# Softmax sums of the last head chunk inverted from PSUM, reciprocals and expert split moved, in a fused three-layer kernel

## Chip, cores and metric

One core of a Trainium2 chip runs the whole kernel. The metric is device microseconds (us) of one execution, as the median of several runs. TensorE is called PE below, VectorE DVE, ScalarE ACT, GpSimd POOL and SyncE SP.

## The reference

Three layers with residuals on `x` of 2 x 512 x 512, each behind a layer norm: cross-attention to 8192 context rows, a causal 16-head attention with low-rank projections, and a mixture of 16 experts whose queries, keys and values feed one more attention.

```python
x = x + _L0_xattn_ref(_layernorm(x), ctx_1024, ctx_1024, mask, ...)
# second layer: 16 heads of 32, causal
scores = jnp.where(causal, jnp.einsum('bqhd,bkhd->bhqk', Q, K) / math.sqrt(D_K), -jnp.inf)
attn = jax.nn.softmax(scores, axis=-1)
out = jnp.einsum('bhqk,bkhd->bqhd', attn, V).reshape(Bx, Sx, 512) @ W_o
# third layer: gate, then experts
logits = xn @ sn - jax.nn.sigmoid(gates)          # 16 experts
gated = jax.nn.relu(logits)                       # top 2 where no expert is on
w = jax.nn.softmax(masked, axis=-1)
q = moe_proj(q_proj)                              # sum over e of w[n,e] * (x @ p[e]); k and v alike
o = softmax(q k^T / sqrt(h)) v
out = einsum('enh,ehc->nc', w * o, o_proj)
```

The change touches the end of the second layer and the start of the third.

## The kernel before

Everything concerned is in `attention_and_experts`. Each engine has its own program, written out by hand, and works through it in order; semaphores carry the waits. There are `NT` = 8 tiles of 128 rows (four for each of the two batches), `DC` = 4 chunks of 128 columns, `NH` = 16 heads, four heads to a chunk, and `NS` = 16 products `s` of probabilities and values: eight pairs of heads times two batches, so that chunk c is made of s = 4c to 4c+3.

**The head loop.** For k = 0 to 17 PE computes the scores of head k in six units (L1139, L1142), the row maxima's scores of head k+2 (L1121), turns the maxima of head k+1 (L1128), and multiplies probabilities with values for s = k-2 (L1162). DVE reduces the maxima (L1507) and splits their turned row (`max_low`, L1513); POOL then sends that row by DMA into row 96 and 97 of the head's `qk` operand (`max_rows`, L973); PE's first unit of that head waits for this DMA (`max_in`). SP sends each head's queries and keys into `qk` (`load`, L926), four heads ahead. ACT makes the probabilities (L1364), copies the unnormalised output to `oT`, an alias of `acc` (`outputs`, L1374), and copies the softmax sums, which PE puts beside it, to `hb`, named `head_sum_rows` (`sums`, L1381).

**The reciprocals.** POOL sends two rows of `hb` for each s to `head_sums` (L1011), and DVE inverts a whole chunk at once, 32 partitions of 128 columns (`invert`, L1537): chunk 0 in its pass over head 9, chunk 1 in that over head 13, chunks 2 and 3 after the last maxima. SP writes the inverses to DRAM (L939) and reads them back, each row broadcast to 32 partitions (L944), into an idle quarter of `oT`: this is `spread`. For chunk 0 it stands behind the load of head 11, for chunk 1 behind the last load. It also waits until POOL is done with the chunk before. POOL multiplies and splits the result in two halves of float32r (`normalise`, L1016 to L1018, one batch of a chunk at a time), at k = 9, 10, 13 and 14, between `sums` of one head and `max_rows` of the next, and at the end for chunks 2 and 3.

**The output projection.** `output(t, chunks)` multiplies the halves with Wo (L1235), 3 matmuls for each tile and chunk. The first six tiles do chunks 0 to 2, then the same six do chunk 3; each waits by `o_split` for its batch's half. Tiles 6 and 7 follow. DVE adds the result to `x` (`add_out`) and the third layer norm follows tile by tile; PE turns the normed tiles (L1245), multiplies with the gate matrix (`logits`, L1252, L1254), and between these does the first tiles of expert 0 (`expert`, L1266).

**The gate and the experts.** After `logits(7)` DVE computes the gate's weights `w` in some 30 small operations (L1587 to L1619). PE's tiles of expert 0 fill the eight PSUM banks; the next tile needs a bank that DVE has emptied with `w` (L1630). POOL splits each expert's weights into halves (L1043, L1045, L1046, L1048), two experts in flight: the split of expert 2 overwrites expert 0's halves and waits until PE has done all tiles of expert 0:

```python
pool.wait_ge(raw_in[j], r * 64)
pool.wait_ge(y_ready, r * U + (j * NT - NT))
```

From there on PE runs the experts, then the last attention, to the end.

Of the kernel before, what the change touches and what calls it, by code (L numbers as in the profile page):

```python
# [779 lines left out]
def attention_and_experts(nc, T, io):  # L780
# [15 lines left out]
    YBANK = (3, 4, 5, 0, 1, 6, 7, 2)  # L796
    EARLY = 6

    GROUPS = [(which, c, half) for c in range(DC) for half in range(2) for which in range(2)]
# [6 lines left out]
    with ExitStack() as ctx:  # L806
# [75 lines left out]
        sums_in, inv_ready, spread_in = [m.sem(f"sums_in{i}") for i in range(2)], m.sem("inv_ready"), m.sem("spread_in")  # L882
        inv_out, inv_rows = m.sem("inv_out"), nc.dram_tensor("inv_rows", (P, P), F32).ap()
        eps_set, scale3_ready = m.sem("eps_set"), m.sem("scale3_ready")
# [30 lines left out]
        with nc.Block() as block:  # L915

            @block.sync
            def _(sp):
# [27 lines left out]
                for h in range(NH):  # L946
                    load(h)
                    if h == 11:
                        spread(0)
                for c in range(1, DC - 1):  # L950
                    spread(c)
                sp.wait_ge(pv_ready, NS)
                spread(DC - 1)
                qkv = [io[n].rearrange("e (c p) h -> e p c h", p=P) for n in ("qp", "kp", "vp")]
# [12 lines left out]
            def _(pool):  # L967
# [45 lines left out]
                def normalise(c, b):  # L1013
# [5 lines left out]
                                       ALU.subtract).then_inc(o_split, 1)  # L1019

                max_rows(0)
                for k in range(1, NH + 3):
                    if k < NH:
                        max_rows(k)
                    if k >= 3:
                        sums(k - 3)
                    if k in (9, 10, 13, 14):
                        normalise((k - 9) // 4, (k - 9) % 4)
                    if k >= NH + 1:
                        normalise(2, k - NH - 1)  # L1030
                normalise(3, 0)
                normalise(3, 1)

                with pool.Fori(1, E // 2 + 1) as r:
                    for j in range(2):
                        e = r * 2 + (j - 2)
                        if j == 1:
                            pool.wait_ge(out_ready, NT)
                        pool.wait_ge(raw_in[j], r * 64)
                        pool.wait_ge(y_ready, r * U + (j * NT - NT))  # L1040
                        apart(pool, T["waited"])
                        raw_j = raw[j][:].rearrange("p c n h -> p c (n h)")
                        pool.tensor_copy(whi[j], raw_j).then_inc(split[j], 1)  # L1043
                        pool.wait_ge(split[j], r * 4 + 1)
                        pool.tensor_tensor(wlo[j], raw_j, whi[j].bitcast(F32), ALU.subtract).then_inc(split[j], 1)  # L1045
                        pool.tensor_copy(T["ohi"][:, bass.ds(e, 1)], oraw[:].unsqueeze(1)).then_inc(split[j], 1)  # L1046
                        pool.wait_ge(split[j], r * 4 + 3)
                        pool.tensor_tensor(T["olo"][:, bass.ds(e, 1)], oraw[:].unsqueeze(1),  # L1048
                                           T["ohi"][:, bass.ds(e, 1)].bitcast(F32), ALU.subtract).then_inc(split[j], 1)

            @block.tensor
            def _(pe):
# [92 lines left out]
                def value(pair, b, tiles):  # L1145

                    s = pair * B + b
                    if 0 in tiles:
# [4 lines left out]
                        if s >= 2:  # L1153
                            pe.wait_ge(o_copied, s - 1)
                            pe.wait_ge(l_copied, s - 1)
                    v0, l0 = 2 * (pair % 2), 2 - 2 * (pair % 2)
# [71 lines left out]
                def output(t, chunks):  # L1228
# [3 lines left out]
                    for d in chunks:  # L1232
                        pe.wait_ge(o_split, B * d + t // QT + 1)
                        for k, (a, b) in enumerate(halves):
# [42 lines left out]
                pe.wait_ge(p_ready, NH * NU)  # L1277
                for t in range(EARLY):
                    if OUT[t] == COLSQ:
                        pe.wait_ge(colsq_copied, 2)  # L1280
                    output(t, range(DC - 1))
                for t in range(EARLY):
                    output(t, (DC - 1,))
                pe.wait_ge(sim_split, 2)
                output(6, range(DC))
                pe.wait_ge(o_copied, NS)
                pe.wait_ge(l_copied, NS)
                turn(0)
# [24 lines left out]
                pe.wait_ge(x2_ready, 8)  # L1313
                expert(1, 4)
                logits(7).then_inc(logits_ready, 1)
                pe.wait_ge(lo_ready, NT)
                expert(1, 5)
                expert(1, 6)
# [8 lines left out]
            def _(act):  # L1327
# [97 lines left out]
                for k in range(NH + 2):  # L1425
                    for u in range(NU if k < NH else 0):
# [3 lines left out]
                        if u == 2 and k >= 2:  # L1430
                            outputs(k - 2)
                        if u == 3 and k >= 2:
                            sums(k - 2)
                    if k == NH:
                        act.activation(primed[:, 0:1], varp[:, NT - 1:NT], ACT.Sqrt).then_inc(colsq_copied, 1)
                    if k >= NH:
                        outputs(k - 2)
                        sums(k - 2)
                act.wait_ge(colsq_ready, 1)
# [20 lines left out]
            def _(dve):  # L1460
# [78 lines left out]
                for h in range(2, NH):  # L1539
# [3 lines left out]
                    for t in range(2, NT):  # L1543
                        row_max(h, t)
                        if t == 2 and h in (9, 13):
                            invert((h - 9) // 4)
                max_low(NH - 1)
                invert(2)
                invert(3)

# [363 lines left out]
```

## Time and profile before

| | us |
|---|---|
| median of 3 runs | 913.84 (912.9 to 916.19) |
| profiled execution, its own time | 913.21 |
| its span | 911.3 |
| PE busy | 854.2 (94%) |
| DVE busy | 452.8 (50%) |
| POOL busy | 297.5 (33%) |
| ACT busy | 243.9 (27%) |

The mean granted clock of PE over the span is 0.981 of full speed. The page says for each engine how long it was busy; what an engine waited for, and how long, is in the view of waits; the timeline gives each instruction with its start and length; the view by stretches gives busy time and PE's granted clock in stretches one chooses. Lines are those of the kernel before; the changed kernel has the same code 1 line higher or some 10 to 20 lines lower.

### The profile page before, as it was taken

The numbers are of one execution on the slowest core, as the hardware profiler recorded it, in microseconds if no ns is written. First come the engines' busy times: TensorE is split into PE (matmuls) and PEld (weight loads), VectorE is DVE, ScalarE is ACT, GpSimd is POOL, SyncE is SP. The second block draws the span as 40 slices with busy tenths as digits, with TensorE's granted clock in tenths as the row PEclk, the third lists the DMA queues.
The fourth block names the chain that finished last, engine by engine and source line by source line (L and its number), as shares of the span: only waits on it lengthen the run. The fifth ranks groups of instructions, "written<-read, shape, count | busy, mean of one in ns | idle before, by whom it ended". The sixth has DMA issues, their size and how long they took to land. (4 is left out here: it accounts for less than half of the span.)

```text
span 911.3 us, 13399 instructions
## 1 busy us (share of the span) xinstructions
PE 854.2 (94%) x4707; PEld 712.9 (78%) x4707; DVE 452.8 (50%) x992; ACT 243.9 (27%) x520; POOL 297.5 (33%) x260
## 2 busy tenths in 40 slices
PE   6888999999998997997889959999999999899997
PEld 5667888888886765564547959999999999777885
DVE  5945444444445757675504672222222222267777
ACT  3333232323231375554551600000000000143221
POOL 0009732233203111325546323353443533012333
PEclk9999999999999999998989979999999999999999
DMA  8223211111100135554303311113112110000001
GB/s 340 87 104 105 72 46 47 58 46 58 46 0 3 47 75 121 105 123 106 85 26 105 93 47 45 48 46 92 46 57 81 46 58 0 1 1 0 24 24 47
DMA packets 49675, 58.29 MB, mean 64 GB/s; under 512 B 5080, under 2 KB 33760, under 8 KB 49120
## 3 DMA queue, kind: packets, MB, share of 16 engines
q1 hardware_dynamic: 47584, 57.53, 21.5%
q8 instruction: 25, 0.41, 0.2%
q0 software_dynamic: 2048, 0.20, 0.2%
q14 instruction: 18, 0.15, 0.0%
HBM read 42.77 MB, written 2.16 MB: 49 GB/s over the span
## 5 line engine op out<-in xcount | busy, mean ns | idle before, releaser
L1625 DVE SCALAR_TENSOR_TENSOR acc<-ps,w,acc 128x384 f32<-128x384 f32 x120 | 74.2, 618 | 174.7 <-PE ps L1266 174.7
L1266 PE MATMUL ps<-Wv_hi,head_qkT 128*128 128x384 f32 x512 | 131.7, 339 | 9.3 <-DVE acc L1630 9.3
L1266 PE MATMUL ps<-expert_hi,head_qkT 128*128 128x384 f32 x512 | 130.6, 336 | 0.0
L1266 PEld LDWEIGHTS ps<-Wv_hi,head_qkT 128*128 128x128 f32 x512 | 93.6, 190 | 9.6 <-issue 9.6
L1266 PEld LDWEIGHTS ps<-expert_hi,head_qkT 128*128 128x128 f32 x512 | 92.2, 188 | 0.0
L1266 PE MATMUL ps<-Wv_lo,head_qkT 128*128 128x384 f32 x256 | 86.6, 338 | 0.0
L1266 PE MATMUL ps<-expert_lo,head_qkT 128*128 128x384 f32 x256 | 85.6, 334 | 0.0
L1507 DVE CUSTOM_DVE_ANT_0 ps<-ps,tri 128x128 f32<-128x128 f32 (+3 forms) x128 | 62.6, 504 | 34.1 <-PE ps L1121 33.8
L1842 DVE SCALAR_TENSOR_TENSOR x<-ps,w,x 128x512 f32<-128x512 f32 x96 | 68.2, 749 | 19.6 <-PE ps L1747 19.6
L1757 ACT COPY qkT<-ps 128x512 f32<-128x512 f32 x4 | 2.2, 594 | 255.1 <-PE ps L1698 255.1
L539 ACT ACTIVATE probs<-probs,shift 128x512 f32<-128x512 f32 x32 | 23.2, 724 | 141.4 <-DVE shift L728 141.4
L434 PE MATMUL ps<-ctx_hi,probsT_hi 128*128 128x512 f32 x128 | 52.6, 411 | 3.7 <-issue 2.9
L1747 PE MATMUL ps<-O_hi,y_outT_hi 128*128 128x512 f32 x128 | 53.5, 418 | 2.0 <-ACT aside L1785 0.8
L1121 PE MATMUL ps<-qk 96*128 96x128 f32 (+3 forms) x128 | 47.7, 380 | 4.9 <-DVE head_max L1507 4.2
L413 PE MATMUL ps<-ctxT_hi,g_hi 128*128 128x512 f32 x128 | 50.6, 395 | 1.6 <-DVE ctxT_lo L714 1.6
L413 PE MATMUL ps<-ctxT_hi,g_lo 128*128 128x512 f32 x128 | 51.0, 399 | 0.0
L1747 PE MATMUL ps<-O_lo,y_outT_hi 128*128 128x512 f32 x128 | 50.5, 395 | 0.0
L1139 PE MATMUL ps<-qk 98*128 98x512 f32 (+3 forms) x128 | 40.4, 361 | 10.7 <-DMA qk<-max_row_lo 9.8
L1747 PE MATMUL ps<-O_hi,y_outT_lo 128*128 128x512 f32 x128 | 50.4, 394 | 0.0
L434 PE MATMUL ps<-ctx_lo,probsT_hi 128*128 128x512 f32 x128 | 50.4, 394 | 0.0
L413 PE MATMUL ps<-ctxT_lo,g_hi 128*128 128x512 f32 x128 | 50.4, 393 | 0.0
L724 DVE CUSTOM_DVE_ANT_0 probs<-ps,mask_bias 128x512 f32<-128x512 f32 x32 | 22.1, 691 | 56.6 <-PE ps L413 55.5
(308 smaller groups left out, 1902.6 us busy)
## 6 DMA issues: line engine op xcount, KB each, us to landing
qk<-head_qkT SPq DMA_DIRECT2D x48, 256.0 KB, 4.4
ctx_raw<-in_ctx_dram SPq DMA_DIRECT2D x10, 1024.0 KB, 5.0
expert_raw<-in_qp_dram SPq DMA_DIRECT2D x16, 256.0 KB, 2.9
expert_raw<-in_kp_dram SPq DMA_DIRECT2D x16, 256.0 KB, 3.8
expert_raw<-in_vp_dram SPq DMA_DIRECT2D x16, 256.0 KB, 4.1
expert_out_raw<-in_op_dram SPq DMA_DIRECT2D x16, 256.0 KB, 2.7
x<-in_x_dram SPq DMA_DIRECT2D x2, 1024.0 KB, 11.4
mask_rows_a<-in_mask_dram SPq DMA_DIRECT2D x2, 1024.0 KB, 14.1
```

The source lines that it names most:

```text
L413: ins = pe.matmul(ps[:, SCORE + u % 2], a[:, d, tile(u)], b[:, s, d], start=n == 0, stop=n == 3 * DC - 1)
L434: ins = pe.matmul(ps[:, PV + u % 2], a[:, u % 2, k * P:(k + 1) * P], b[:, s, k], start=n == 0, stop=n == 3 * KC - 1)
L539: act.activation(p[:, u % 2], p[:, u % 2], ACT.Exp, bias=shift[:, u, bass.ds(r, 1)], scale=1.0, accum_out=rsum[:, u, bass.ds(r, 1)]).then_ ...
L724: dve.tensor_tensor_reduce(out=p[:, u % 2], in0=ps[:, SCORE + u % 2], in1=bias[:, u % QT], scale=1.0, scalar=LOWEST, op0=ALU.add, op1=ALU.max,
L1121: pe.matmul(ps[:, ROW + t % 2, 0:(q + 1) * P], qk3[j][0:3 * DK, 0, t * P:(t + 1) * P], qk3[j][0:3 * DK, 1, b * S:b * S + (q + 1) * P], sta ...
L1139: pe.matmul(ps[:, UNIT + g, col:col + wide], qk3[j][:, 1, k0:k0 + P], qk3[j][:, 0, k0:k0 + wide], start=col == 0, stop=False, skip_group_c ...
L1266: ins = pe.matmul(ps[:, YBANK[t], 0:Q3], a[:, d, tile(t)], b[j][:, d], start=i == 0, stop=i == 3 * DC - 1)
L1507: dve.tensor_tensor_reduce(out=ps[:, ROW + t % 2, 0:n], in0=ps[:, ROW + t % 2, 0:n], in1=tri[:, S - n:S], scale=1.0, scalar=LOWEST, op0=AL ...
L1625: dve.scalar_tensor_tensor(out=y[:, t], in0=ps[:, YBANK[t], 0:Q3], scalar=w[:, t, bass.ds(r * 2 + (j - 2), 1)], in1=y[:, t], op0=ALU.mult, ...
L1747: ins = pe.matmul(ps[:, UNIT + n % 3], a[:, t], b[:, e], start=i == 0, stop=i == 2)
L1757: act.copy(qkT[:, which, b * S:(b + 1) * S], ps[:, UNIT + which]).then_inc(qk_copied, 1)
L1842: dve.scalar_tensor_tensor(out=x[:, t], in0=ps[:, UNIT + n % 3], scalar=w[:, t, e:e + 1], in1=x[:, t], op0=ALU.mult, op1=ALU.add).then_inc ...
```

## The change

Five edits. The reciprocals of chunks 0 and 1 are taken one head earlier on DVE, their `spread` stands behind the loads of heads 10 and 14, and POOL normalises these chunks one head later. The sums of the last chunk (s = 12 to 15) are no longer copied by ACT, sent by POOL, inverted as rows and spread by SP: DVE inverts them where they stand in PSUM, 64 partitions of 512 columns for each s, into `hb` at the partitions where POOL needs them (`invert_pair`), and POOL normalises each s by itself (`normalise_pair`). The output projection finishes the first batch (tiles 0 to 3) before it begins tiles 4 and 5. POOL's split of an expert waits until DVE has added the tiles of the expert two before, not until PE has computed them. And `logits(7)` stands ahead of `expert(1, 4)`, where it stood behind it.

```diff
+    LAST = NS - NS // DC
...
                 for h in range(NH):
                     load(h)
-                    if h == 11:
-                        spread(0)
-                for c in range(1, DC - 1):
-                    spread(c)
+                    if h in (10, 14):
+                        spread((h - 10) // 4)
+                spread(2)
                 sp.wait_ge(pv_ready, NS)
-                spread(DC - 1)
...
+                def normalise_pair(s):
+                    pair, b = divmod(s, B)
+                    c, at = pair // 2, slice(2 * (pair % 2) * DK, (2 * (pair % 2) + 2) * DK)
+                    pool.wait_ge(o_split, 2 * (DC - 1) + s - LAST)
+                    pool.wait_ge(o_copied, s + 1)
+                    pool.wait_ge(late_inv, s - LAST + 1)
+                    link(pool.tensor_tensor(oT[at, c, side(b)], oT[at, c, side(b)], hb[at, s % 2], ALU.mult))
+                    link(pool.tensor_copy(oThi[at, c, side(b)], oT[at, c, side(b)]))
+                    pool.tensor_tensor(oTlo[at, c, side(b)], oT[at, c, side(b)], oThi[at, c, side(b)].bitcast(F32),
+                                       ALU.subtract).then_inc(o_split, 1)
...
-                for k in range(1, NH + 3):
-                    if k < NH:
-                        max_rows(k)
-                    if k >= 3:
+                for k in range(1, NH):
+                    max_rows(k)
+                    if 3 <= k < LAST + 3:
                         sums(k - 3)
-                    if k in (9, 10, 13, 14):
-                        normalise((k - 9) // 4, (k - 9) % 4)
-                    if k >= NH + 1:
-                        normalise(2, k - NH - 1)
-                normalise(3, 0)
-                normalise(3, 1)
+                    if k in (10, 11, 14, 15):
+                        normalise((k - 10) // 4, (k - 10) % 4)
+                normalise(2, 0)
+                normalise(2, 1)
+                for s in range(LAST, NS):
+                    normalise_pair(s)
+                pool.wait_ge(o_split, 2 * (DC - 1) + NS - LAST)
...
-                        pool.wait_ge(y_ready, r * U + (j * NT - NT))
+                        pool.wait_ge(y_added, r * U + (j * NT - NT))
...
-                            pe.wait_ge(l_copied, s - 1)
+                            pe.wait_ge(l_copied, min(s - 1, LAST))
+                        if s >= LAST + 2:
+                            pe.wait_ge(late_inv, s - 1 - LAST)
...
-                        pe.wait_ge(o_split, B * d + t // QT + 1)
+                        pe.wait_ge(o_split, B * d + t // QT + (3 if d == DC - 1 else 1))
...
-                for t in range(EARLY):
-                    if OUT[t] == COLSQ:
-                        pe.wait_ge(colsq_copied, 2)
-                    output(t, range(DC - 1))
-                for t in range(EARLY):
-                    output(t, (DC - 1,))
+                for some in (range(QT), range(QT, EARLY)):
+                    for t in some:
+                        if OUT[t] == COLSQ:
+                            pe.wait_ge(colsq_copied, 2)
+                        output(t, range(DC - 1))
+                    for t in some:
+                        output(t, (DC - 1,))
...
                 pe.wait_ge(x2_ready, 8)
-                expert(1, 4)
                 logits(7).then_inc(logits_ready, 1)
                 pe.wait_ge(lo_ready, NT)
+                expert(1, 4)
...
-                        if u == 3 and k >= 2:
+                        if u == 3 and 2 <= k < LAST + 2:
                             sums(k - 2)
...
-                        if t == 2 and h in (9, 13):
-                            invert((h - 9) // 4)
+                        if t == 2 and h in (8, 12):
+                            invert((h - 8) // 4)
+                def invert_pair(s):
+                    pair = s // B
+                    v0, l0 = 2 * (pair % 2) * DK, (2 - 2 * (pair % 2)) * DK
+                    dve.wait_ge(pv_ready, s + 1)
+                    dve.reciprocal(hb[v0:v0 + 2 * DK, s % 2], ps[l0:l0 + 2 * DK, PV + s % 2]).then_inc(late_inv, 1)
...
                 invert(2)
-                invert(3)
+                for s in range(LAST, NS):
+                    invert_pair(s)
```

POOL's queue in the head loop, around the first normalising of chunk 0 (`qk_1` and `qk_2` are the operands of heads 9 and 10, so the rows show which head's maxima are sent). Before:

```order
L1011 DMA head_sums<-head_sum_rows 4x1x128 x2
L973 DMA qk_1<-max_row_hi 1x8x128
L973 DMA qk_1<-max_row_lo 1x8x128
L1011 DMA head_sums<-head_sum_rows 4x1x128 x2
L1016 TENSOR_TENSOR acc<-acc 128x512
L1017 CAST head_qkT<-acc 128x512
L1018 TENSOR_TENSOR head_qkT<-acc,head_qkT 128x512
L973 DMA qk_2<-max_row_hi 1x8x128
L973 DMA qk_2<-max_row_lo 1x8x128
```

In the changed kernel:

```order
L1010 DMA head_sums<-head_sum_rows 4x1x128 x2
L972 DMA qk_2<-max_row_hi 1x8x128
L972 DMA qk_2<-max_row_lo 1x8x128
L1010 DMA head_sums<-head_sum_rows 4x1x128 x2
L1015 TENSOR_TENSOR acc<-acc 128x512
L1016 CAST head_qkT<-acc 128x512
L1017 TENSOR_TENSOR head_qkT<-acc,head_qkT 128x512
L972 DMA qk_3<-max_row_hi 1x8x128
L972 DMA qk_3<-max_row_lo 1x8x128
```

The three normalising instructions moved from ahead of head 10's maxima to behind them and behind the next sums; they now stand ahead of head 11's maxima (`qk_3`).

POOL's queue after the last head's maxima. Before (the three instructions of the second batch and of chunk 3 follow, nine more):

```order
L973 DMA qk_3<-max_row_hi 1x8x128
L973 DMA qk_3<-max_row_lo 1x8x128
L1011 DMA head_sums<-head_sum_rows 4x1x128 x6
L1016 TENSOR_TENSOR acc<-acc 128x512
L1017 CAST head_qkT<-acc 128x512
L1018 TENSOR_TENSOR head_qkT<-acc,head_qkT 128x512
L1011 DMA head_sums<-head_sum_rows 4x1x128 x2
```

In the changed kernel (three triples of 128 partitions stand in a row, the last of them shown, then four of 64 partitions, the first shown):

```order
L1015 TENSOR_TENSOR acc<-acc 128x512
L1016 CAST head_qkT<-acc 128x512
L1017 TENSOR_TENSOR head_qkT<-acc,head_qkT 128x512
L1026 TENSOR_TENSOR acc<-acc,head_sum_rows 64x512
L1027 CAST head_qkT<-acc 64x512
L1028 TENSOR_TENSOR head_qkT<-acc,head_qkT 64x512
```

The sums' transfers between and ahead of the triples are gone, and the last chunk has four triples of half the partitions where it had two.

SP's queue in the head loop (`qk_2` is the load of head 10 in the second row before and the first row after). Before:

```order
L926 DMA qk_1<-head_qkT 32x2x1024 x3
L926 DMA qk_2<-head_qkT 32x2x1024 x3
L926 DMA qk_3<-head_qkT 32x2x1024 x3
L939 DMA inv_rows<-head_sums_inv 32x128
L944 DMA acc<-inv_rows 32x1024 x4
L926 DMA qk_0<-head_qkT 32x2x1024 x3
L926 DMA qk_1<-head_qkT 32x2x1024 x3
```

In the changed kernel:

```order
L927 DMA qk_2<-head_qkT 32x2x1024 x3
L940 DMA inv_rows<-head_sums_inv 32x128
L945 DMA acc<-inv_rows 32x1024 x4
L927 DMA qk_3<-head_qkT 32x2x1024 x3
L927 DMA qk_0<-head_qkT 32x2x1024 x3
L927 DMA qk_1<-head_qkT 32x2x1024 x3
```

The write of the inverses and their four broadcasts moved from behind the load of head 11 to ahead of it.

## Rows read from the trace of the kernel before

**Rows 1.** View of waits, PE: waited for, us in total, times, longest.

```profile
PE ps L1139 <- DMA qk<-max_row_lo: 9.8, 5, 4.5
PE ps L1266 <- DVE acc L1630: 9.3, 1, 9.3
```

**Rows 2.** View by stretches: start:end, length, busy (instructions) PE to POOL, PEclk, DMA.

```profile
404.31:410.90 6.59, 6.54 (x56) 4.05 (x56) 4.48 (x18) 3.89 (x10) 2.06 (x4) 1.00 0.58 125
...
417.64:422.19 4.55, 0.01 (x1) 0.00 (x1) 0.81 (x3) 0.65 (x2) 4.39 (x8) 0.69 0.72 153
...
430.37:438.27 7.90, 6.88 (x56) 3.99 (x54) 6.03 (x21) 5.23 (x12) 2.94 (x6) 1.00 0.51 103
...
451.37:454.22 2.85, 0.00 (x0) 0.00 (x1) 0.79 (x3) 0.63 (x2) 2.84 (x6) 0.87 0.04 7
...
462.23:467.85 5.62, 5.13 (x46) 2.82 (x47) 0.00 (x0) 3.74 (x8) 1.03 (x2) 1.00 0.01 1
467.85:472.40 4.55, 4.55 (x66) 2.04 (x65) 0.00 (x0) 4.13 (x8) 1.04 (x3) 1.00 0.02 5
...
538.50:542.00 3.50, 3.32 (x10) 3.35 (x11) 3.50 (x8) 0.00 (x0) 0.00 (x0) 0.50 0.87 263
```

**Rows 3.** The same view, with the wait of PE inside the output projection.

```profile
474.85:476.81 1.96, 0.00 (x0) 0.00 (x0) 0.00 (x0) 0.00 (x0) 1.88 (x3) 1.00 0.00 0
...
478.80:480.90 2.10, 2.10 (x7) 1.62 (x6) 1.99 (x2) 0.00 (x0) 1.96 (x3) 0.52 0.00 0
```

**Rows 4.** Timeline of POOL: start, length, engine, line, operation, count, idle before.

```profile
411.22 1.03 POOL L1011 DMA_DIRECT2D head_sums<-head_sum_rows  x2 [3.47 <-ACT head_sum_rows L1381]
...
417.81 0.57 POOL L973 DMA_DIRECT2D qk<-max_row_hi  x1
...
451.32 0.57 POOL L973 DMA_DIRECT2D qk<-max_row_hi  x1
...
486.63 1.30 POOL L1016 TENSOR_TENSOR acc<-acc 128x512 f32<-128x512 f32 x1 [5.51 <-DMA acc<-inv_rows]
...
489.95 1.29 POOL L1016 TENSOR_TENSOR acc<-acc 128x512 f32<-128x512 f32 x1
...
531.11 3.42 POOL L1045 TENSOR_TENSOR expert_lo<-expert_raw,expert_hi 128x1536 fp32r<-128x1536 f32 x1
```

**Rows 5.** Timeline of SP's DMA queue, the load behind the first spread.

```profile
412.20 27.47 SPq L926 DMA_DIRECT2D qk<-head_qkT  x12
```

**Rows 6.** Timeline of PE: gate squares, two output groups, the second turn.

```profile
472.30 1.06 PE L1274 MATMUL ps<-simsq,ones 128*128 128x16 f32 x8
...
488.14 0.62 PE L1235 MATMUL ps<-Wv_hi,head_qkT 128*128 128x512 f32 x2
...
488.82 0.62 PE L1235 MATMUL ps<-Wv_hi,head_qkT 128*128 128x512 f32 x2
...
500.80 0.60 PE L1245 MATMUL ps<-ident,acc 128*128 128x128 f32 x4
```

**Rows 7.** Timeline of DVE: a chunk's reciprocal, and part of the gate.

```profile
456.67 0.94 DVE L1537 RECIPROCAL head_sums_inv<-head_sums 32x128 f32<-32x128 f32 x1
...
523.10 0.29 DVE L1587 COPY acc<-ps 128x128 f32<-128x128 f32 x1 [1.48 <-PE ps L1254]
...
529.15 0.23 DVE L1608 TENSOR_SCALAR acc<-acc 128x128 f32<-128x128 f32 x1
...
529.74 1.37 DVE L1611 TENSOR_SCALAR acc<-acc 128x128 f32<-128x128 f32 x1
531.14 3.47 DVE L1612 TENSOR_SCALAR acc<-acc 128x128 f32<-128x128 f32 x1
534.65 0.58 DVE L1613 TENSOR_TENSOR acc<-acc 128x128 f32<-128x128 f32 x1
...
535.59 1.08 DVE L1615 TENSOR_TENSOR acc<-acc,gate_words 128x128 f32<-128x128 f32 x1
```

**Rows 8.** The page, costliest groups: count, busy, mean ns, idle before and releaser.

```profile
L1625 DVE SCALAR_TENSOR_TENSOR acc<-ps,w,acc 128x384 f32<-128x384 f32 x120 | 74.2, 618 | 174.7 <-PE ps L1266 174.7
```

More of the change, by code:

```diff
@@ L882, in attention_and_experts @@
         sums_in, inv_ready, spread_in = [m.sem(f"sums_in{i}") for i in range(2)], m.sem("inv_ready"), m.sem("spread_in")
-        inv_out, inv_rows = m.sem("inv_out"), nc.dram_tensor("inv_rows", (P, P), F32).ap()
+        late_inv, inv_out, inv_rows = m.sem("late_inv"), m.sem("inv_out"), nc.dram_tensor("inv_rows", (P, P), F32).ap()
         eps_set, scale3_ready = m.sem("eps_set"), m.sem("scale3_ready")
@@ L1286, in _ @@
                 pe.wait_ge(o_copied, NS)
-                pe.wait_ge(l_copied, NS)
+                pe.wait_ge(late_inv, NS - LAST)
                 turn(0)
@@ L1437, in _ @@
                         outputs(k - 2)
-                        sums(k - 2)
                 act.wait_ge(colsq_ready, 1)
```

## The prediction

> **What bounds the kernel now.** I read the views in this order: PE's waits, the stretches around the longest of them, and then the timelines of the engines that PE waits for. PE is busy 94% of the span, and after 542 us it computes experts and the last attention almost without a wait; nothing in the change touches the length of that work. So the change can only gain where PE waits or is slow between about 410 and 542 us. The view of waits names two causes there [rows 1]: five waits for the DMA that brings a head's row maxima, 9.8 us, and one of 9.3 us for DVE's first weighted expert tile, that is, for the gate. The stretches show what a wait costs behind it: after a wait of 1.96 us the granted clock stood at 0.52 a few us later [rows 3], that is mostly at the lower of its two levels (1.2 of 2.4 GHz), and after the wait for the gate 3.5 us ran at 0.50, which loses 3.5 x 0.5 = 1.75 us [rows 2].
>
> **The head loop.** An undisturbed head takes 6.6 us [rows 2]. POOL sends the maxima of the next head some 2.4 us after a head's start and they land just in time. For head 10 POOL sent its two sums from 411.22 to 412.25, then waited for the spread inverses and normalised, and sent the maxima only at 417.81; PE stood still until 422.19 [rows 2, 4]. Head 11 took 7.90 instead of 6.6 us, with the reciprocal of chunk 1 between DVE's maxima, and head 14 began after another 2.85 us of waiting [rows 2].
>
> The change puts normalising behind the next maxima and the next sums, and has the inverses there by then, so the wait for their DMA goes. What stays is the normalising itself, one step of 3.31 us (486.63 to 489.95 [rows 4]), ahead of the following maxima. I follow it from head 9's start at 410.90:
> - SP's spread now stands ahead of the load of head 11. Before, the load behind a spread went out at 412.20, 1.3 us after head 9's start released it [rows 2, 5]. A load has some slack ahead of its first reader; no row shows it alone. Between nothing and 1.3 us I take 0.5, nearer to nothing because the load is issued a head ahead: head 10 starts at 410.90 + 6.6 + 0.5 = 418.0.
> - POOL's sums go out 0.3 us after a head's start (411.22 for 410.90), 6.9 us after the start of the head before, and take 1.03 [rows 2, 4]: until 419.3; the step until 422.65; only then the maxima of head 11. From issue to PE's start was 4.4 us once (417.81 to 422.19) and 2.9 once (451.32 to 454.22) [rows 2, 4]; I take 3.4 here: head 11 starts at 426.0, a wait of 1.4.
> - The second step (sums 424.9 to 425.95, step to 429.25) again holds up the maxima by 0.9 us; with 4.1 us, head 12 starts at 433.4. It started at 438.27 [rows 2]: 4.9 us earlier.
> - Head 13, with another 0.5 for the load of head 15: 440.5. Sums 6.9 us later (447.4 to 448.4), step to 451.75, maxima of head 15; with 2.9 us (no loads are left) head 15 starts at 454.65, after a wait of 2.0.
>
> DVE's reciprocals of 0.94 us [rows 7] move from the passes over heads 9 and 13 to those over 8 and 12; the second then falls ahead of the wait at head 11 and is hidden. ACT's four copies and POOL's eight transfers of the last sums go; I count nothing for them, because POOL's later steps set the end.
>
> **The tail.** POOL: the maxima of head 15 until 452.85, last step of chunk 1 to 456.15, then chunk 2 is written out and spread. That trip took 5.51 us on POOL [rows 4]: 461.65. Then two steps for chunk 2 and, for the first batch, three of the four new steps (s = 12, 13, 14): 5 x 3.31 = 16.55, so at 478.2 the first four tiles may take their last chunk. No row has a step on 64 partitions. Its price lies between the 3.31 of 128 partitions with the same 512 columns and half of it, 1.65; I take 3.31, the row with the same length of columns. The Trainium skill (GPSIMD Engine Reference, Architecture) lets each of the eight cores serve its own 16 partitions, by which half the partitions save nothing; by this the sum stays as it is, and no run here shows it.
>
> PE: head 15 takes 5.62, the last two products 4.55 [rows 2], so they end at 464.8; DVE's reciprocals of 64 x 512 from PSUM are new. The row of 128 columns took 0.94, so 512 take up to 3.8; a lower bound is 0.94 itself. With 3.8 the second ends at 462.9 and holds the last product up by 0.5 us (465.3); the third and fourth are ready by about 470, ahead of POOL's third new step. Gate squares 0.9 us and twelve groups of three matmuls at 0.69 [rows 6] bring PE to 474.5, where it waits 3.7 us until 478.2. Twenty groups are left ahead of the second turn: 13.8, and the first turn's 0.6 [rows 6]: 492.6. Such a wait dropped the clock before, so 1.75 more: 494.3. The second turn started at 500.80 [rows 6]. Heads and tail together: **6.5 us**. Behind it the order is PE's own until the last logits.
>
> **The gate.** DVE had stood idle 1.48 us for the last logits [rows 7], which stood behind a tile of expert 0 that nobody waited for. Moved ahead of it: **1.5 us**, at most the idle time. Four operations of the gate are too long for their kind: 1.37 and 3.47 against the 0.23 of the same operation at 529.15, 0.58 and 1.08 against the 0.29 of the same size at 523.10 [rows 7], an excess of 1.14 + 3.24 + 0.29 + 0.79 = 5.46. The 3.47 ends at 534.61, where POOL's instruction of the expert split ends at 534.53 [rows 4]. With the split waiting for DVE's sums of expert 0, POOL does nothing in the gate: **5.5 us**. The cover: the split of about 5 us then has one expert's time less eight small sums; eight tiles at (74.2 + 174.7) / 120 = 2.07 us are 16.6 us [rows 8]. In the steady loop each split starts one sum of 0.62 us later, also inside this. Nothing is counted for it. After the gate PE will wait some 1.6 instead of 9.3 us; the clock may stay up and give 1.75 back, but a wait of 1.96 dropped it [rows 3], so I count nothing.
>
> **Sum.** 6.5 + 1.5 + 5.5 = 13.5 us. The profiled execution took 913.21, so 899.7; the median of the runs shown is 913.84, 0.6 above it: **900.3**.
>
> **Rivals.**
> - *The new steps are cheap* (0.12). At 1.65 each POOL is done at 461.65 + 6.62 + 4.95 = 473.2, PE never waits, the second turn is at 474.5 + 14.4 = 488.9, 5.4 us better, and the clock may add 1.75: 893 to 895. For it: half the data. Against it: the columns, 512, are the same.
> - *The waits move more than they shrink* (0.18). Both spreads now run between loads, and their 1.3 us, the 4.4 us landing and a cold stretch at heads 11 and 15 can all fall due: about 1.6 + 1.0 + 1.75 on POOL's chain. The tail's gain falls from 6.5 to about 2.2: 904 to 905. The order speaks for it: a step still stands ahead of heads 11, 12 and 15.
> - *The gate stays slow* (0.05): another POOL instruction falls into it, the split of expert 1 if tail and loads shift; then 5.5 us are missing: 905.6. The Trainium skill (SBUF — State Buffer, SBUF: two separate sides) has a GpSimd instruction and a VectorE one that needs the shared port exclude each other for the whole instruction, by which any overlap would cost as much again; the four rows above agree. Against it: expert 1's split may start at about 492 and needs some 7 us, and the gate starts at 515.
> - *The reciprocals hold the kernel up* (0.03, slower). They queue one after another on DVE, the third one frees the last steps of the first batch. The gain of 13.5 us is gone if the third ends at about 489 instead of 466, so from some 12 us each on. For it: reading PSUM with 512 columns has no row. Against it: 0.94 for 128 columns asks for thirteen times that.
>
> **How the numbers follow.** The forecast, 897 to 903, has 0.60; what is left, 0.02, is gains that cancel for no reason I see. The range leaves out part of the cheap case, of the moved waits, and the last two: 893.5 to 906. A measurement of this kernel tells about 0.5% from no change, 4.6 us. Faster by more than that (under 909.3) 0.92: the forecast, the two neighbours and most of the slow gate; within 0.05; slower 0.03.
>
> **What would show it.** In the new profile the four gate operations take 0.23 to 0.29 us and PE's wait for the first weighted tile falls from 9.3 to 1 to 3 us. DVE's idle time ahead of the gate is near nothing. PE's largest wait for row maxima is near 2 us instead of 4.5. POOL's steps on 64 partitions take 3.3 us, and PE waits for POOL 3 to 4 us ahead of the first last-chunk group. The prediction is wrong if the second turn does not move to 491 to 498, or if the splits make PE wait for an expert's halves.

## The result and the profile after

The changed kernel takes **900.56 us** (median of 4 runs, 899.93 to 901.04) for 913.97 of the kernel before beside it (4 runs, 912.9 to 916.19): ratio 0.985, 95% interval 0.983 to 0.987. Forecast were 900.3 and a range of 893.5 to 906.0. A second measurement, on the chip of a later experiment, gave 902.66 us, ratio 0.987 (0.986 to 0.989). The profiled execution took 901.04, span 899.2, mean granted clock 0.984.

The stations of the path, in us from the start of the span. The forecast column follows from the prediction's terms; behind the second turn it keeps the lengths of before, less 1.5 for the swap and 5.46 for the gate.

| station | before | forecast | after |
|---|---|---|---|
| head 12 starts | 438.27 | 433.4 | 432.58 |
| gate squares (last product done) | 472.30 | 465.3 | 465.28 |
| first group of the last chunk may start | – | 478.2 | 478.73 |
| second turn | 500.80 | 494.3 | 495.91 |
| first operation of the gate | 523.10 | 515.1 | 517.77 |
| first tile of expert 1 | 538.68 | 525.2 | 528.24 |
| end of span | 911.3 | 897.8 | 899.2 |

PE's waits in the whole span, as answer to [rows 1]: in all, times, longest.

```profile
PE ps L1149 <- DMA qk<-max_row_lo: 5.2, 5, 1.7
...
PE ps L1247 <- POOL head_qkT L1028: 4.0, 1, 4.0
```

The waits for row maxima have fallen from 9.8 to 5.2 us, the longest from 4.5 to 1.7. The 9.3 us for the gate are gone altogether. New are 4.0 us for POOL's steps on the last chunk. The stretches, for [rows 2, 3]: head 11, head 12, the first 5.45 us of head 15, the new wait, what follows it, the last logits with the tiles of expert 0 behind them, the first tiles of expert 1; columns as there.

```profile
424.65:432.58 7.93, 6.70 (x56) 3.93 (x54) 5.43 (x21) 4.83 (x10) 5.83 (x9) 1.00 0.50 105
432.58:440.53 7.95, 7.95 (x56) 4.44 (x56) 3.70 (x14) 3.22 (x8) 1.16 (x3) 0.79 0.68 167
...
454.00:459.45 5.45, 5.45 (x40) 2.38 (x40) 2.00 (x1) 1.52 (x3) 2.04 (x3) 0.69 0.13 47
...
474.70:478.73 4.03, 0.01 (x2) 0.01 (x1) 0.00 (x0) 0.00 (x0) 3.75 (x4) 0.93 0.00 0
478.73:485.14 6.41, 6.41 (x15) 5.02 (x16) 3.66 (x10) 1.41 (x3) 5.75 (x5) 0.51 0.00 1
515.90:522.50 6.60, 6.60 (x24) 6.60 (x25) 4.98 (x19) 1.42 (x2) 0.00 (x0) 0.50 0.00 0
528.24:531.74 3.50, 3.50 (x22) 3.50 (x22) 3.50 (x8) 0.00 (x0) 0.15 (x1) 1.00 0.00 0
```

PE runs 6.4 us at the lower level (1.2 GHz) behind the new wait, and 6.6 us behind the waits ahead of the last logits, where the kernel before ran at 1.00. The 3.5 slow microseconds behind the gate are gone. Heads 12 and 15 ran at 0.79 and 0.69 behind their waits. POOL's timeline, for [rows 4]: chunk 0 behind the maxima, the trip of chunk 2, the first step on 64 partitions, the split of expert 2.

```profile
417.54 1.03 POOL L1010 DMA_DIRECT2D head_sums<-head_sum_rows  x2 [3.38 <-ACT head_sum_rows L1394]
418.59 1.29 POOL L1015 TENSOR_TENSOR acc<-acc 128x512 f32<-128x512 f32 x1
...
461.89 1.28 POOL L1015 TENSOR_TENSOR acc<-acc 128x512 f32<-128x512 f32 x1 [5.70 <-DMA acc<-inv_rows]
...
468.60 1.29 POOL L1026 TENSOR_TENSOR acc<-acc,head_sum_rows 64x512 f32<-64x512 f32 x1
469.95 0.61 POOL L1027 CAST head_qkT<-acc 64x512 fp32r<-64x512 f32 x1
470.63 1.30 POOL L1028 TENSOR_TENSOR head_qkT<-acc,head_qkT 64x512 fp32r<-64x512 f32 x1
472.01 1.29 POOL L1026 TENSOR_TENSOR acc<-acc,head_sum_rows 64x512 f32<-64x512 f32 x1
...
531.59 1.47 POOL L1053 CAST expert_hi<-expert_raw 128x1536 fp32r<-128x1536 f32 x1 [28.21 <-DVE acc L1649]
```

Normalising waits for no DMA at chunk 0 any more, and a step on 64 partitions takes 472.01 - 468.60 = 3.41 us, no less than one on 128. DVE's timeline, for [rows 7]: the reciprocals, and the gate.

```profile
452.64 3.36 DVE L1563 RECIPROCAL head_sum_rows<-ps 64x512 f32<-64x512 f32 x1
459.49 10.03 DVE L1563 RECIPROCAL head_sum_rows<-ps 64x512 f32<-64x512 f32 x3 [3.49 <-PE ps L1174]
...
517.77 0.29 DVE L1606 COPY acc<-ps 128x128 f32<-128x128 f32 x1 [1.02 <-PE ps L1266]
...
524.40 0.23 DVE L1630 TENSOR_SCALAR acc<-acc 128x128 f32<-128x128 f32 x1
524.66 0.23 DVE L1631 TENSOR_SCALAR acc<-acc 128x128 f32<-128x128 f32 x1
524.92 0.29 DVE L1632 TENSOR_TENSOR acc<-acc 128x128 f32<-128x128 f32 x1
...
525.57 0.29 DVE L1634 TENSOR_TENSOR acc<-acc,gate_words 128x128 f32<-128x128 f32 x1
```

The four long operations are back at 0.23 and 0.29. DVE still stands idle 1.02 us ahead of the gate.

So the sum came out. Whether its terms belong to the edits that the prediction gave them to, one trace can't say: all five edits act on one path.

### The profile page after: what moved, and what is told of

The parts are those of the page before. It is cut to its first block and busy times, and to the rows that moved or that the text cites. A ratio compares the mean times of both kernels' runs of the same rounds, so it can differ in the third digit from the quotient of the medians.

```text
span 899.2 us, 13393 instructions
## 1 busy us (share of the span) xinstructions
PE 854.2 (95%) x4707; PEld 713.5 (79%) x4707; DVE 458.3 (51%) x995; ACT 241.7 (27%) x516; POOL 299.5 (33%) x258
## 5 line engine op out<-in xcount | busy, mean ns | idle before, releaser
L1278 PE MATMUL ps<-expert_hi,head_qkT 128*128 128x384 f32 x512 | 132.4, 339 | 0.0
L434 PE MATMUL ps<-ctx_hi,probsT_lo 128*128 128x512 f32 x128 | 50.7, 396 | 0.0
```

Source lines behind the costliest of these rows:

```text
L434: ins = pe.matmul(ps[:, PV + u % 2], a[:, u % 2, k * P:(k + 1) * P], b[:, s, k], start=n == 0, stop=n == 3 * KC - 1)
L1278: ins = pe.matmul(ps[:, YBANK[t], 0:Q3], a[:, d, tile(t)], b[j][:, d], start=i == 0, stop=i == 3 * DC - 1)
```

## The experiments

All are timed beside the kernel before, whose medians were 914.0 to 914.6 us (912.3 to 918.7). The stations are from each one's profiled execution; "tail" is from the gate squares to the second turn, "rest" from there to the end of the span.

| kernel | median us | ratio to before | gate squares | tail | rest |
|---|---|---|---|---|---|
| before | – | 1 | 472.30 | 28.5 | 410.5 |
| split alone | 910.20 | 0.996 (0.994 to 0.997) | 474.51 | 28.6 | 405.8 |
| swap alone | 904.88 | 0.990 (0.988 to 0.993) | 471.16 | 29.2 | 403.2 |
| heads alone | 905.88 | 0.991 (0.989 to 0.993) | 463.85 | 28.5 | 412.0 |
| tail alone | 909.78 | 0.994 (0.992 to 0.996) | 472.01 | 23.4 | 412.5 |
| changed, first run | 900.56 | 0.985 (0.983 to 0.987) | 465.28 | 30.6 | 403.3 |
| changed, again | 902.66 | 0.987 (0.986 to 0.989) | 465.62 | 31.8 | 403.7 |
| changed, old order | 894.59 | 0.978 (0.975 to 0.980) | 465.20 | 24.7 | 403.7 |
| changed, split back | 901.73 | 0.986 (0.983 to 0.988) | 465.18 | 31.8 | 403.6 |
| changed, swap back | 906.44 | 0.990 (0.987 to 0.993) | 465.71 | 31.8 | 407.7 |
| heads and swap alone | 897.26 | 0.982 (0.979 to 0.984) | 462.94 | 28.9 | 403.0 |
| changed, DVE's steps | 893.34 | 0.977 (0.976 to 0.979) | 465.27 | 23.5 | 403.3 |

The four parts alone gain 4.3, 9.6, 8.6 and 4.7 us against 914.5, 27 in all; together they gave 13.4. They overlap, and the next runs show where.

**The split alone**, in the kernel before:

```diff
-                        pool.wait_ge(y_ready, r * U + (j * NT - NT))
+                        pool.wait_ge(y_added, r * U + (j * NT - NT))
```

> The kernel before with one edit: the split of experts 2 and on waits for DVE's sums instead of PE's products. Theory (POOL and DVE exclude each other): the gate's four long operations fall to 0.23 to 0.29 us, the gate is 5.46 us shorter, PE's wait for the first weighted tile falls from 9.3 to about 3.8 us; 913.9 - 5.5 = 908.4 us, or 906.7 if the 3.5 us at half clock behind the wait disappear as well (1.75 us). Rival (the long operations have a cause of their own, such as reading PSUM beside PE): the gate stays at 14.8 us and the time at 913 to 914.

The wait for the first weighted tile, and the stretch behind it:

```profile
PE ps L1266 <- DVE acc L1630: 3.9, 1, 3.9
```

```profile
535.49:538.99 3.50, 3.50 (x11) 3.50 (x12) 3.50 (x7) 0.00 (x0) 0.00 (x0) 0.50 0.00 0
```

The gate fell to 9.3 us and the wait from 9.3 to 3.9 us, as the theory says. The slow stretch behind the wait stayed. The median of 910.2 is 1.8 above the 908.4 expected; the profiled run had a wait of 5.2 us for row maxima ahead of the edit, where the kernel before had 4.5. Its rest is shorter by 4.7 us and not by 5.46: what follows the first tile of expert 1 took 0.8 us longer, about as much as it differs between the two profiles of the changed kernel (0.7).

**The swap alone**, in the kernel before:

```diff
-                expert(1, 4)
                 logits(7).then_inc(logits_ready, 1)
                 pe.wait_ge(lo_ready, NT)
+                expert(1, 4)
```

> The kernel before with one edit: the last logits ahead of tile 4 of expert 0. Theory of the prediction: DVE's idle 1.48 us ahead of the gate go, 912.4 us, with PE's later wait for the gate unchanged in its end (the split of expert 2 now starts as early against the gate as before). Rival (what the changed kernel's trace shows: the last logits run at half clock there): only 0.4 us, 913.5, not to be told from no change in the times, but seen in the trace as an idle time of about 1.0 us.

Both expectations fall: it gains 9.6 us, not 1.5 or 0.4; between the profiled executions 7.3 of it lie behind the second turn. DVE's gate and first weighted tiles, POOL's split of expert 2, and PE's last logits and the first and last of its products of expert 0 behind them:

```profile
521.91 0.29 DVE L1587 COPY acc<-ps 128x128 f32<-128x128 f32 x1 [0.74 <-PE ps L1254]
...
528.82 0.23 DVE L1612 TENSOR_SCALAR acc<-acc 128x128 f32<-128x128 f32 x1
...
531.29 4.29 DVE L1630 TENSOR_SCALAR acc<-ps,w 128x384 f32<-128x384 f32 x8
```

```profile
533.03 1.47 POOL L1043 CAST expert_hi<-expert_raw 128x1536 fp32r<-128x1536 f32 x1 [23.01 <-PE ps L1266]
```

```profile
520.25 0.25 PE L1252 MATMUL ps<-sim_halves,head_qkT 128*128 128x32 f32 x1 [0.70 <-DVE head_qkT L1565]
...
521.66 0.99 PE L1266 MATMUL ps<-expert_hi,head_qkT 128*128 128x384 f32 x2
...
532.53 0.34 PE L1266 MATMUL ps<-expert_lo,head_qkT 128*128 128x384 f32 x1
```

In the kernel before, POOL's split of expert 2 began inside the gate:

```profile
529.51 1.52 POOL L1043 CAST expert_hi<-expert_raw 128x1536 fp32r<-128x1536 f32 x1 [18.90 <-PE ps L1266]
```

The gate is undisturbed although the split's wait is the old one. That wait is for PE's last product of expert 0. This product ends at 532.9 us, where it ended at 529.3 before and let POOL's split into the gate; the gate, which now begins at 521.91, is over at 531.3. From the end of the logits of tile 6 (519.55) PE took 13.32 us to that product, where the same work took 9.50 at 1.00 before: 0.70 are the wait for DVE's turned tile, which the moved tile of expert 0 used to cover, and 3.1 the lower level of the clock behind it. So the swap alone did put the split behind the gate, but most of the delay is the slow stretch. At full clock the product would have ended near 529.8 (an estimate: 519.55 + 0.70 + 9.50), still inside the gate, and the split would have met the gate's last operations. In every run with the swap the clock fell there; none shows the swap with the split's old wait at full clock. And PE has work until the weights are there, so both the wait of 9.3 us and the slow stretch behind it go.

**The heads alone**: reciprocals, `spread` and normalising of chunks 0 and 1 moved, in the kernel before.

```diff
-                    if h == 11:
-                        spread(0)
-                for c in range(1, DC - 1):
-                    spread(c)
+                    if h in (10, 14):
+                        spread((h - 10) // 4)
+                spread(2)
...
-                    if k in (9, 10, 13, 14):
-                        normalise((k - 9) // 4, (k - 9) % 4)
+                    if k in (10, 11, 14, 15):
+                        normalise((k - 10) // 4, (k - 10) % 4)
...
-                        if t == 2 and h in (9, 13):
-                            invert((h - 9) // 4)
+                        if t == 2 and h in (8, 12):
+                            invert((h - 8) // 4)
```

> The kernel before with one edit: reciprocals, spreads and normalising of chunks 0 and 1 at other heads; the last chunk still by transfers, the order of the tail, the gate and the split as before. Theory (PE's end of the products sets the tail): heads 11 to 15 start 4.5 to 6 us earlier, the last product ends near 466, and the old tail of 27.4 us from the first output group to the second turn follows it: second turn near 494.5, 907 to 908 us. Rival (POOL's and the transfers' chain of the last chunks sets the tail): the heads gain 5 us and PE waits for it in the output projection, second turn later than 497, 910 to 913 us.

The products end 8.5 us earlier and the old tail follows at its old length, 28.5. PE's timeline, the longest wait of the tail and the second turn:

```profile
481.59 0.73 PE L1234 MATMUL ps<-Wv_hi,head_qkT 128*128 128x512 f32 x2 [1.95 <-POOL head_qkT L1017]
...
492.34 0.60 PE L1244 MATMUL ps<-ident,acc 128*128 128x128 f32 x4
```

Theory right, with the products 2 us earlier than the 466 expected and the median below the 907 to 908. In the rest 1.5 us are lost again, because the tile of expert 0 ahead of the last logits ran slow. More than that: this second turn lies 3.6 us **ahead** of the changed kernel's 495.91, which has the reciprocals from PSUM as well.

**The tail alone**: the changed kernel with heads, split and swap as before, so the reciprocals from PSUM and the new order of groups are left. Against the kernel before, in short:

```diff
                 invert(2)
-                invert(3)
+                for s in range(LAST, NS):
+                    invert_pair(s)
...
-                normalise(3, 0)
-                normalise(3, 1)
+                for s in range(LAST, NS):
+                    normalise_pair(s)
...
-                for t in range(EARLY):
-                    output(t, (DC - 1,))
+                for some in (range(QT), range(QT, EARLY)):
```

> The changed kernel with its heads, its split and its gate as before: the last chunk's reciprocals from PSUM and the new order of output groups alone. Theory (the tail's wait in the changed kernel comes from POOL's normalising of chunk 1 moved behind head 15): here POOL is free some 3 us earlier against PE, five steps end at about 478 to 481 while PE needs twelve groups until 481.7, no wait or under 1 us, second turn near 496 to 497 for 500.8: 909 to 910 us. Rival (the new order costs more than the transfers saved): PE waits 3 us or more with a cold stretch behind it, second turn at 500 or later, 913 to 915 us.

PE waits nowhere in the output projection, the tail takes 23.4 us for 28.5, and the second turn is at 495.43. The median is 909.8, as expected. Part of the gain is lost behind it: the tile of expert 0 ahead of the last logits now ran slow, and DVE stood idle 3.03 instead of 1.48 us ahead of the gate.

```profile
519.28 0.29 DVE L1607 COPY acc<-ps 128x128 f32<-128x128 f32 x1 [3.03 <-PE ps L1267]
```

So the new tail is worth 5 us where POOL has time, and costs 2.1 to 3.3 us on top of the new heads (30.6 to 31.8 for 28.5).

**The changed kernel with the old order of output groups:**

```diff
-                for some in (range(QT), range(QT, EARLY)):
-                    for t in some:
-                        if OUT[t] == COLSQ:
-                            pe.wait_ge(colsq_copied, 2)
-                        output(t, range(DC - 1))
-                    for t in some:
-                        output(t, (DC - 1,))
+                for t in range(EARLY):
+                    if OUT[t] == COLSQ:
+                        pe.wait_ge(colsq_copied, 2)
+                    output(t, range(DC - 1))
+                for t in range(EARLY):
+                    output(t, (DC - 1,))
```

> The changed kernel with the output groups in the order of the kernel before (six tiles' first three chunks, then the last chunk of all six). Theory (the 4.03 us that PE waits for POOL's steps, and the half clock behind them, come from the new order on top of the later heads): six more groups of 0.69 us stand ahead of the wait, PE is at 478.6 when the first batch is split at 478.7, and waits 0.6 us for the second batch at 482.1; second turn near 490 for 495.91, 894 to 896 us. Rival (the wait only moves behind tiles 0 to 3 and the clock falls there just the same): 898 to 900 us.

PE's timeline at the two waits for POOL and at the second turn, and the stretches that are slow in the changed kernel:

```profile
479.01 0.73 PE L1247 MATMUL ps<-Wv_hi,head_qkT 128*128 128x512 f32 x2 [0.27 <-POOL head_qkT L1028]
...
482.42 0.72 PE L1247 MATMUL ps<-Wv_hi,head_qkT 128*128 128x512 f32 x2 [0.38 <-POOL head_qkT L1028]
...
489.86 0.60 PE L1257 MATMUL ps<-ident,acc 128*128 128x128 f32 x4
```

```profile
474.70:478.73 4.03, 4.03 (x18) 2.99 (x16) 0.00 (x0) 0.00 (x0) 3.81 (x4) 1.00 0.00 0
478.73:485.14 6.41, 5.76 (x25) 4.43 (x25) 4.06 (x11) 1.41 (x3) 5.70 (x6) 1.00 0.01 4
```

PE works through the whole 4.03 us in which it stood still, with the first three chunks of tiles 4 and 5, and stays at 1.00. The second turn comes 6.1 us earlier and the median falls to 894.6. On top of the moved heads this one edit of the five is a loss, of 6 us against the first measurement of the changed kernel and 8 against the second, 6.1 between the second turns.

**The changed kernel with the split's wait back**, and **with the swap back**: the first two diffs reversed.

> The changed kernel with the split of experts 2 and on waiting for PE's products again, as before. Theory of the prediction (the split's new wait is what keeps POOL out of the gate): the gate is 5.5 us longer and PE waits for it, 906 to 908 us. Rival, which the run with the swap alone suggests (the swap makes PE end the last product of expert 0 behind the gate, so the split starts behind it under either wait): same gate of 9.3 us, split near 528 instead of 531.6, 900 to 901.5 us, no difference.

> The changed kernel with the last logits behind tile 4 of expert 0 again, as before. Theory (the split's wait keeps the gate at 9.3 us without the swap, but PE runs out of products 3.9 us ahead of the weights and its clock falls, as in the run with the split alone): gate start 22.3 to 23.8 us behind the second turn, PE waits 3.9 us, 3.5 us at half clock, 902.5 to 905 us. Theory of the prediction (the swap is worth DVE's idle time of 1.5 us alone): 902.4 us without a cold stretch.

Without the split's new wait: 901.7 us, against 900.6 and 902.7 of the changed kernel. POOL's split of expert 2:

```profile
529.27 1.47 POOL L1053 CAST expert_hi<-expert_raw 128x1536 fp32r<-128x1536 f32 x1 [24.83 <-PE ps L1278]
```

It starts behind the gate, which ended at 528.13. The rival is right: beside the swap, with the slow stretch that came with it, this edit does nothing that these times show. Without the swap: 906.4, some 4 to 6 us slower; the gate is clean, but PE waits 3.9 us and is slow again behind it. The gate began 23.9 us behind the second turn, just above the 22.3 to 23.8 expected, and the wait in the tail was 5.5 us in this run for the 4.0 of the changed kernel's first, which accounts for a median above 902.5 to 905.

**Heads and swap alone**, in the kernel before: the two diffs above, nothing else.

> The kernel before with two edits: the moved reciprocals of chunks 0 and 1, and the last logits ahead of tile 4 of expert 0. No reciprocals from PSUM, old order of the tail, split on PE's products. Theory (these two make the whole gain, and the new tail costs some on top of the heads): second turn near 492.3 as in the run with the heads alone, and 403.2 us from there to the end of the span as in the run with the swap alone: span 895.5, 897.5 us, some 3 us faster than the changed kernel. Rival (each part adds its own): the changed kernel is faster by the tail's 4.7 us, here 905.

Second turn 491.87, rest 403.0, 897.3 us: theory right. Two of the five edits make a faster kernel than all five.

**DVE takes the steps of the last chunk.** The changed kernel with the old order of groups, and with `normalise_pair` in DVE's program behind the four reciprocals; a semaphore of its own, `late_split`, releases PE.

```diff
+                for s in (LAST, LAST + 2, LAST + 1, LAST + 3):
+                    normalise_pair(s)
...
-                        pe.wait_ge(o_split, B * d + t // QT + (3 if d == DC - 1 else 1))
+                        pe.wait_ge(*((late_split, 2 * (t // QT) + 2) if d == DC - 1 else (o_split, B * d + t // QT + 1)))
```

> The changed kernel with the output groups in the old order and with the four steps of the last chunk on DVE behind its reciprocals (each pair of the first batch ahead of the second's) instead of on POOL. Theory (in the tail PE waits for POOL's six steps alone): DVE is done by about 478, POOL's two steps of chunk 2 by about 469, PE does not wait in the output projection, second turn near 489, 893 to 894 us, 1 us ahead of the run with the old order. Rival (DVE's steps slow POOL's steps of chunk 2 or come late): PE waits over 1 us again, 895 to 897 us.

> The changed kernel once more, on the same chip as the run with DVE's steps, so that the two can be compared: 900 to 902 us, the wait of 4 to 5.6 us for POOL's steps in it again.

893.3 us (892.7 to 895.0) for 902.7 (901.8 to 904.6) of the changed kernel on the same chip. DVE's timeline, the first step, and an operation of the gate beside POOL's next split:

```profile
469.54 0.69 DVE L1559 TENSOR_TENSOR acc<-acc,head_sum_rows 64x512 f32<-64x512 f32 x1
470.26 0.42 DVE L1560 CAST head_qkT<-acc 64x512 fp32r<-64x512 f32 x1
470.72 0.68 DVE L1561 TENSOR_TENSOR head_qkT<-acc,head_qkT 64x512 fp32r<-64x512 f32 x1
...
477.12 1.33 DVE L1588 TENSOR_SCALAR egate<-egate 128x16 f32<-128x16 f32 x1
```

```profile
476.60 1.82 POOL L1041 CAST expert_hi<-expert_raw 128x1536 fp32r<-128x1536 f32 x1 [8.27 <-DVEq L1586]
```

A step takes 1.89 us on DVE (471.43 at the next one's start) for 3.41 on POOL. PE waits nowhere in the tail and the second turn is at 488.72, 1.1 us ahead of the run with the old order. That 1.1 us goes with PE's two waits for POOL's late batches there; between the medians, 893.3 and 894.6, taken on two chips, the ranges touch.

## Why the prediction was right, and where it was not

The time was right, and so was every station up to the wait in the tail, in part by luck. Two of the edits were credited with what another one did or took.

- **The head loop: right in what moved, its agreement in part luck.** Head 12 was forecast at 433.4 and came at 432.58, the end of the last product at 465.3 and 465.28. The wait of 1.4 us at head 11 did not come: POOL sent its maxima at 421.88, not 422.65, and PE started at 424.65. Head 12 waited 1.18 us and head 15 1.45, where 0.8 and 2.0 stood in the sum. Against that, two slow stretches behind these waits had no term: head 12 ran 7.95 us at 0.79, and head 15's first 5.45 us ran at 0.69, some 1.7 us lost in each. In the second measurement neither was slow, and from head 9's start to the last product's end it took 52.1 us where the first took 54.6 and the forecast 54.4. The rival of moved waits named such stretches; its loss did not come in full.
- **New steps and reciprocals: right.** 3.41 us for the 3.31 taken, which ends the rival of cheap steps. This agrees with what the prediction took from the Trainium skill (GPSIMD Engine Reference, Architecture), that each of POOL's cores serves its own 16 partitions. The reciprocals take 3.34 to 3.36 us, inside 0.94 to 3.8, and held the last product up by 0.3 us (the heads alone start it without a gap).
- **The wait in the tail: right, its clock too small.** PE was to wait 3.7 us until 478.2; it waited 4.03 until 478.73. Behind it 6.41 us ran at 0.51 and lost 3.1 us, where I took the 1.75 of the stretch behind the wait for the gate [rows 2]. That is most of the 1.6 us by which the second turn came late.
- **What the prediction did not ask of the tail.** It summed heads and tail to 6.5 us and so hid that the new order takes 6.1 us away: the same working has twelve groups ahead of the wait, and six more, 4.1 us, with nothing to wait for, stood ready in the old order. The step that failed is not a number but the missing comparison of the new order with the old one at the new times.
- **The swap: wrong.** "At most the idle time", 1.5 us: alone it gave 9.6, 7.3 of them behind the second turn. The step looked at who waits for the logits and not at what becomes later, the end of expert 0 and with it the start of POOL's split. That this end came late enough was mostly the slow clock's doing, which no row of before showed there.
- **The split: right in mechanism, wrong in credit.** POOL beside the gate costs 5.46 us, and the gate fell from 14.78 to 9.32 exactly. But beside the swap the new wait did nothing in these runs; alone it gains 4.3. The sum did not count the same us twice, since the swap was priced by the idle time alone. Swap and gate were to give 7.0 us together, and the rest fell from 410.5 to 403.3, by 7.2; that these meet is luck, as the next point shows.
- **Errors that cancelled.** Of the swap's 1.5 us only 0.44 came (22.30 to 21.86 us from second turn to gate), because the last logits ran at the lower level. After the gate I expected a wait of 1.6 us and counted no gain of clock; there was no wait, because PE, slowed, came to expert 1 only when the gate was done, and 1.7 us came back. Late by 1.6 in the tail and 1.1 ahead of the gate, 0.35 behind it, early by 1.7: 1.4 us against the profiled forecast of 897.8.

The Trainium skill (SBUF — State Buffer, SBUF: two separate sides) was cited for POOL and DVE shutting each other out. The runs bound that. In the second measurement a reciprocal from 459.82, with POOL idle throughout, took 3.36 us and the next one, nearly all of it beside POOL's steps, 3.35, and POOL's steps kept their length. The gate's operations were stretched, and so was the one of 1.33 us above: it ended at 478.45, 0.03 behind POOL's instruction, and in the changed kernel, where it took 0.37, at 469.92, again 0.03 behind POOL's. The same section limits the lock to DVE operations in a two-port mode or with two inputs in SBUF. The reciprocals have one input, in PSUM, so they are not of the second kind, and their length agrees; which mode they ran in no row shows.

**Open** stays why the clock falls ahead of the last logits. PE's order there is the same in the kernel before, with the split alone, the heads alone, the tail alone and the swap back, with the same waits of 0.6 us at the turns; the tile ahead of the logits ran at 1.00 in the first two (2.20 us) and slower in the others (3.70, 3.30 and 3.72 us). No run here separates what stood ahead of it. It is worth 1 to 1.5 us ahead of the gate. Behind the logits it cost little in the changed kernel: at full clock PE would have come to expert 1 at about 524.9 (an estimate, 528.24 less half of 6.6) and waited for the gate.

## What to carry to other kernels

Work moved on the engine that bounds a kernel moves two things: what waits for the moved work, and what is released by the work that now ends later; the swap gained 9.6 us where the first alone promised 1.5, and most of the delay that made the difference was a slow stretch that no one had planned. When a change moves the arrival of data, ask again which work can stand ahead of the wait: six groups of 0.69 us put behind it cost 4 us of standing still and 3 of half clock. And where a forecast's sum holds, taking edits out one by one still pays: two of these five made a kernel 3 to 5 us faster than the five did, and one was a loss.

## What the runs showed of the hardware

- DVE's reciprocal took 3.34 / 512 = 6.5 ns for each column with 64 partitions from PSUM, and 0.94 / 128 = 7.3 ns with 32 partitions from SBUF; a multiplication of the same 64 x 512 took 0.69 us, a fifth of it.
- POOL takes the same 1.29, 0.61 and 1.30 us for 64 partitions as for 128; DVE does the 64-partition step in 0.69, 0.42 and 0.68.
- After a wait of 4.03 us PE ran 6.41 us at half clock, after 0.70 us (behind two of 0.60) 6.6 us, after 3.9 us only 3.5 (at the gate with the split alone), and after 9.3 us 3.5 too (at the gate before): in these runs the length of the slow stretch does not follow the length of the wait.
